# GATv2 pass: both ends of an edge summed in PSUM, scores made as rows

## The chip, the cores and the metric

One core of one Trainium2 chip runs the whole program. The metric is the device time of one execution in microseconds (us); the time before is the median of three runs.

## The reference

Four graph layers follow one another on 6250 nodes of 128 features and 100000 edges sorted by destination: GAT, GCN, PNA and GATv2, each on the layer norm and relu of the rows. The change is in GATv2, whose reference is:

```python
x_l = x @ W_l + b_l
x_r = x @ W_r + b_r
h = x_l[src] + x_r[dst]
h = jnp.where(h >= 0, h, NEG_SLOPE * h)          # NEG_SLOPE = 0.2
e = h @ att
e_max = jax.ops.segment_max(e, dst, num_segments=n)
alpha = jnp.exp(e - e_max[dst])
denom = jax.ops.segment_sum(alpha, dst, num_segments=n)
out = jax.ops.segment_sum((alpha / denom[dst])[:, None] * x_l[src], dst, num_segments=n)
```

## The kernel before

Edges are cut into steps of at most 128 edges whose destinations lie in one tile of 128 nodes. Eight steps are a group, and there are 104 groups (832 steps). Each layer has a pass over the groups and a stage between the passes that makes the next layer's table in DRAM.

**Data of the pass.** For each step GpSimd gathers 128 rows of the table of x_l (`gather_step`, L898) into `G`, four groups deep; a row has 129 numbers, x_l and a last one, 0.2 att x_l. x_r stays on the chip, negated, as `XR3n`, and is split at the start into three bf16 parts, `XR`. ScalarE makes for each group a bf16 matrix `ST` of ones and zeros that says which node of the tile each edge ends in (`node_slots`, L1514: a square, L1520, and a relu, L1523), and VectorE makes the same the other way round as `S` (`onehots`, L1602).

**One group, in its written order.** `destinations` (L1684) multiplies the parts of x_r of the step's tile by `ST`: three bf16 passes a step into `NX`, in halves of four steps, h0 and h1. The tile's number is read into a register. ScalarE copies `NX` to `NXS` (L1528). `turn` (L1697) transposes the gathered rows into `GT`. `larger` (L1584) takes the maximum of the two on VectorE, `LZ`, so that the destinations never have to be added. `edge_scores` (L1705) multiplies each step's `LZ`, as 128 weight columns, by the one column 0.8 att and gives columns of scores; `columns_out` (L1628) adds the gathered last column; `step_scores` (L1712) transposes the eight columns to rows. VectorE scans the rows for running maxima (L1596, L1599), `last_of_steps` (L1716), `over_steps` (L1606) and `before_steps` (L1720) carry the maxima from step to step, `maxima` (L1618) gives the differences; ScalarE takes exponentials (L1532, L1534); `turn_weights` (L1724) turns them into columns; ScalarE weights the gathered rows (`RH`, L1543); `sums` (L1732) multiplies them by `S`, and VectorE adds the result to the accumulator (L1648).

**What sets the order.** Every engine runs its own list in the order written, and semaphores tie the lists together. TensorE's list for group k works on three groups at once:

```python
step_scores(k)
sums(k - 1, b + 1, range(0, 3))
last_of_steps(k)
destinations(k + 1, b + 1, tiles, 1)
turn(*nxt, 1)
before_steps(k, b)
sums(k - 1, b + 1, range(3, GROUP))
turn(*then, 0)
turn_weights(k)
edge_scores(k + 1)
destinations(k + 2, b, tiles, 0)
```

ScalarE's list (L1551) is: the copy of half h1 of group k+1, `node_slots` of group k+2, the exponentials and the weighted rows of group k, the copy of half h0 of group k+2. GpSimd issues the eight gathers of a group, each behind one wait on work of two to four groups earlier (L1472 to L1488). SyncE loads the masks. The stage before the pass multiplies each tile by the two weight matrices (L2626, L2628) and VectorE writes x_l to the table's rows and the negated x_r (L2708, L2710).

Of the kernel before, what the change touches and what calls it, by code (L numbers as in the profile page):

```python
# [17 lines left out]
P = 128  # L18
D = 128
# [7 lines left out]
GROUP = 8  # L27
# [24 lines left out]
def whole_program_tensors(nc, ctx):  # L52
# [34 lines left out]
    sb("W3", [D, 2 * D + 1], F32)  # L87
    sb("b3", [P, 2 * D + 1], F32)
    sb("att", [D, 1], F32)
    sb("bias3", [P, D], F32)  # L90
    for name, shape, dt in (
# [9 lines left out]
        ("tab3", (TILES * P, D + 1), F32),  # L101
# [106 lines left out]
def build_steps(nc, g, x, src, dst, w, H0, XPA, lo_f, hi_f):  # L208
    with ExitStack() as ctx:
        def sb(name, shape, dt):  # L210
# [73 lines left out]
            (g["W3"][:, 0:D], w["L3_gnn_W_l"]), (g["W3"][:, D + 1:2 * D + 1], w["L3_gnn_W_r"]),  # L284
            (g["b3"][:, 0:D], w["L3_gnn_b_l"].partition_broadcast(P)),
            (g["b3"][:, D + 1:2 * D + 1], w["L3_gnn_b_r"].partition_broadcast(P)),
# [1087 lines left out]
def gatv2_pass(nc, g, table, minus_xr, ACC, att):  # L1374

# [6 lines left out]
    with ExitStack() as ctx:  # L1382
# [4 lines left out]
        G = sb("G", [P, 4, GROUP, AC + 1])  # L1387
# [7 lines left out]
        NXS = sb("NXS", [P, SLOTS])  # L1395
# [4 lines left out]
        cols = sb("cols", [P, GROUP])  # L1400
# [3 lines left out]
        att_of = sb("att_of", [D, 1])  # L1404
# [9 lines left out]
        GT = ctx.enter_context(nc.psum_tensor("v_GT", [P, SLOTS], F32))  # L1414
        NX = ctx.enter_context(nc.psum_tensor("v_NX", [P, HALF * P], F32))
# [3 lines left out]
        weights, factors = NX[:, 0:GROUP], NX[:, GROUP:2 * GROUP]  # L1419
        scores, columns = ROWS[0:GROUP, 0:P], ROWS[:, P:P + GROUP]  # L1420
        last_row, before = ROWS[0:1, 160:160 + GROUP], ROWS[0:GROUP, 192:193]
# [7 lines left out]
        start = sem("start")  # L1429
        split_step = sem("split_step")  # L1430
# [3 lines left out]
        nx_done = sem("nx_done")  # L1434
        nxs_done = sem("nxs_done")
        gt_done = sem("gt_done")
        lz_done = sem("lz_done")
        columns_done = sem("columns_done")
        cols_in = sem("cols_in")
# [24 lines left out]

        with nc.Block() as block:
# [41 lines left out]
            def _(act):  # L1507
                for j in range(PARTS):
                    tiles = slice(j * per, (j + 1) * per)
                    nc.scalar.copy(XR[:, tiles, 0, :], minus_xr[:, tiles, :]).then_inc(split_step, 1)  # L1510
                    act.wait_ge(acc_done, j + 1)
                    nc.scalar.copy(XR[:, tiles, 1, :], minus_xr[:, tiles, :]).then_inc(split_step, 1)

                def node_slots(k, i, b):  # L1514
# [21 lines left out]
                def weighted_rows(k, b):  # L1536
                    wait_alone(act, r_done, k, stood)
                    wait_alone(act, weights_done, k + 1, stood)
                    nc.scalar.copy(PW[:], NX[:, 0:2 * GROUP]).then_inc(pw_done, 1)
                    wait_alone(act, pw_done, k + 1, stood)  # L1540
                    for s in range(GROUP):
                        wait_alone(act, mm_done, GROUP * (k - 1) + s + 1, stood)
                        nc.scalar.activation(RH[:, s, :], G[:, b, s, 0:AC], ACT.Copy, scale=PW[:, s:s + 1]).then_inc(rh_done, 1)  # L1543
# [3 lines left out]
                destinations(0, 0)  # L1547
                destinations(0, 1)
                destinations(1, 0)

                def body(k, i, b):  # L1551
                    if not is_last(k):
                        destinations(k + 1, 1)
# [4 lines left out]
                    if not (isinstance(k, int) and k >= GROUPS - 2):  # L1558
                        destinations(k + 2, 0)
# [3 lines left out]
            def _(dve):  # L1563
                V = nc.vector
                V.memset(state[:, 0:1], -BIG).then_inc(start, 1)
                V.tensor_copy(nodes, g["iota_row"][:]).then_inc(start, 1)
                V.tensor_scalar(att_of[:], att, 1.0 - SLOPE, None, ALU.mult).then_inc(start, 1)
                for j in range(PARTS):
                    tiles = slice(j * per, (j + 1) * per)
                    dve.wait_ge(split_step, 2 * j + 1)  # L1570
                    V.tensor_tensor(minus_xr[:, tiles, :], minus_xr[:, tiles, :], XR[:, tiles, 0, :], ALU.subtract).then_inc(acc_done, 1)
# [1252 lines left out]
```

## Time and profile before

| | us |
|---|---|
| median of 3 runs (4732.43 to 4742.56) | 4738.97 |
| the profiled execution, its own time | 4735.27 |
| its span, first to last instruction | 4733.5 |
| GATv2 pass, first score product to the last | 3663.6 to 4699.3 |

The profile's page gives for the whole span: TensorE 71% busy, weight loads 61%, VectorE 67%, ScalarE 52%, GpSimd 70%. None is near full, and the pass is a chain of short instructions on five engines, so these shares don't tell what sets the time; the rows below are of the pass itself. Times in a timeline are us from the span's start. A product in f32 is recorded as two TensorE passes, a transpose as one. The granted clock is 1.00 at 2.4 GHz and 0.50 at 1.2 GHz.

### The profile page before, as it was taken

How to read it: one execution, taken by the hardware profiler on the slowest of the kernel's cores; microseconds unless marked ns; L12 is line 12 of the kernel's file. 1: busy time of each engine (PE TensorE's matmuls, PEld its weight loads, DVE VectorE, ACT ScalarE, POOL GpSimd, SP SyncE). 2: the span in 40 equal slices, each digit the busy share in tenths (PEclk: the TensorE clock that was granted, in tenths of full speed). 3: DMA queues.
4: the chain of work that ended last, by engine and by line, in shares of the span. 5: the costliest groups of instructions: out<-in, count | busy, mean ns of one | idle time of the engine just before them, and what ended most of it. 6: DMA issues, size and time to landing. Idle time of an engine off the chain costs nothing. (4 is left out here: it accounts for less than half of the span.)

```text
span 4733.5 us, 95479 instructions
## 1 busy us (share of the span) xinstructions
PE 3339.1 (71%) x21401; PEld 2881.1 (61%) x21402; DVE 3171.7 (67%) x8146; ACT 2448.7 (52%) x5473; POOL 3311.8 (70%) x3507
## 2 busy tenths in 40 slices
PE   4888888887533333444677777777696888888887
PEld 3666666666533333333566666676564777777776
DVE  6888888888533333334577777777656666676677
ACT  5666666665300000000777777777535666666665
POOL 4777777775677777776677777777524677777774
PEclk7555555555755566556799999999897888888887
DMA  7333333332122222211466665666422333333332
GB/s 142 85 86 87 83 86 86 85 86 50 50 52 53 53 52 53 53 52 46 133 186 182 182 185 181 186 185 182 144 62 50 75 79 80 80 80 79 79 80 75
DMA packets 367219, 462.19 MB, mean 98 GB/s; under 512 B 104067, under 2 KB 271235, under 8 KB 367104
## 3 DMA queue, kind: packets, MB, share of 16 engines
q0 software_dynamic: 107648, 226.35, 20.4%
q1 hardware_dynamic: 255344, 232.90, 16.2%
q10 hardware_dynamic: 4112, 1.71, 0.1%
q8 instruction: 36, 0.59, 0.1%
q14 instruction: 79, 0.65, 0.0%
HBM read 327.40 MB, written 134.06 MB: 97 GB/s over the span
## 5 line engine op out<-in xcount | busy, mean ns | idle before, releaser
L898 POOL DMA_INDIRECT e_G<-dr_tab,src_idx x832 | 807.6, 971 | 272.8 <-issue 229.8
L898 POOL DMA_INDIRECT v_G<-dr_tab,src_idx x832 | 793.1, 953 | 264.0 <-issue 231.0
L898 POOL DMA_INDIRECT m_G<-dr_tab,src_idx x832 | 786.9, 946 | 262.8 <-issue 216.1
L1830 POOL DMA_INDIRECT s_G<-dr_tab,chunk_src x784 | 741.4, 946 | 242.0 <-issue 238.7
L1918 PE MATMUL s_OUT<-s_G,s_S 128*128 x1664 | 380.5, 421 | 587.3 <-SPq L1862 559.9
L1918 PEld LDWEIGHTS s_OUT<-s_G,s_S 128*128 128x128 f32 x1664 | 355.1, 325 | 612.5 <-issue 612.5
L1874 DVE TENSOR_TENSOR ACC<-ACC,s_OUT 128x129 f32 x832 | 241.2, 290 | 606.0 <-PE s_OUT L1918 502.2
L1326 PE MATMUL e_OUT<-e_RH,e_S 128*128 128x144 f32 x1664 | 513.1, 477 | 1.9 <-DVE e_RH L1212 1.9
L2369 ACT COPY f_AT<-r_TP 128x512 f32<-128x512 f32 (+1 forms) x13 | 7.2, 555 | 974.9 <-PE r_TP L2391 974.9
L2089 DVE TENSOR_TENSOR ACC<-ACC,m_OUT 128x256 f32 x832 | 347.3, 417 | 224.1 <-PE m_OUT L2171 128.5
L1326 PEld LDWEIGHTS e_OUT<-e_RH,e_S 128*128 128x128 f32 x1664 | 405.9, 327 | 35.3 <-DVE e_RH L1212 18.4
L2170 PE MATMUL m_OUT<-m_G,m_S 128*128 128x128 f32 x1664 | 343.0, 289 | 42.0 <-DVE ACC L2089 41.6
L1648 DVE SCALAR_TENSOR_TENSOR ACC<-ACC,v_R,v_OUT 128x129 f32 x832 | 287.3, 345 | 83.0 <-PE v_OUT L1739 0.8
L2050 ACT COPY m_XB<-m_BK 128x512 f32<-128x512 f32 x416 | 226.9, 587 | 202.8 <-PE m_BK L2154 196.6
L2171 PE MATMUL m_OUT<-m_SQ,m_S 128*128 128x128 f32 x1664 | 330.0, 281 | 0.0
L2145 PE MATMUL m_GT<-eye,m_G 128*128 128x128 f32 x832 | 136.2, 317 | 252.5 <-DMA m_G<-dr_tab,src_idx 200.3
L1238 DVE TENSOR_TENSOR ACC<-ACC,e_OUT 128x144 f32 x832 | 252.8, 304 | 87.0 <-PE e_OUT L1326 1.0
L1739 PE MATMUL v_OUT<-v_RH,v_S 128*128 128x129 f32 x1664 | 309.0, 341 | 1.1 <-ACT v_RH L1543 1.1
L2170 PEld LDWEIGHTS m_OUT<-m_G,m_S 128*128 128x128 f32 x1664 | 263.9, 200 | 66.2 <-DVE ACC L2089 59.1
L1528 ACT COPY v_NXS<-v_NX 128x512 f32<-128x512 f32 x208 | 120.3, 578 | 310.4 <-PE v_NX L1692 302.4
L1085 ACT ACTIVATE e_APART<-iota_row,e_LOC 128x128 bf16<-128x128 f32 x832 | 264.1, 388 | 19.4 <-ACT e_LOC L1081 19.1
L1739 PEld LDWEIGHTS v_OUT<-v_RH,v_S 128*128 128x128 f32 x1664 | 262.8, 240 | 18.5 <-ACT v_RH L1543 11.3
(382 smaller groups left out, 8142.2 us busy)
## 6 DMA issues: line engine op xcount, KB each, us to landing
dr_ends<-m_XB SPq DMA_DIRECT2D x416, 256.0 KB, 3.2
e_LR<-dr_row_loc SPq DMA_DIRECT2D x104, 256.0 KB
m_MS<-dr_row_start SPq DMA_DIRECT2D x104, 256.0 KB
v_LR<-dr_row_loc SPq DMA_DIRECT2D x104, 256.0 KB
e_G<-dr_tab,src_idx POOLq DMA_INDIRECT x832
m_G<-dr_tab,src_idx POOLq DMA_INDIRECT x832
v_G<-dr_tab,src_idx POOLq DMA_INDIRECT x832
s_G<-dr_tab,chunk_src POOLq DMA_INDIRECT x784, 2.5
```

What stands on the lines that cost most here:

```text
L898: pool.indirect_dma_start(out=out, out_offset=None, in_=table, in_offset=bass.IndirectOffsetOnAxis(ap=g["src_idx"][:, step:step + 1], axis ...
L1085: ins = nc.scalar.activation(APART[:, s, :], g["iota_row"][:], ACT.Square, bias=LOC[:, b, s:s + 1], scale=-1.0)
L1238: V.tensor_tensor(dst, dst, OUT[:, s // 3, (s % 3) * AC:(s % 3 + 1) * AC], ALU.add).then_inc(acc_done, 1)
L1326: nc.tensor.matmul(OUT[:, s // 3, (s % 3) * AC:(s % 3 + 1) * AC], S[:, b % 2, s, :], RH[:, b % 2, s, :], start=True, stop=True).then_inc(m ...
L1648: V.scalar_tensor_tensor(dst, dst, R[:, b % 2, s:s + 1], OUT[:, s // 3, (s % 3) * AC:(s % 3 + 1) * AC], ALU.mult, ALU.add).then_inc(acc_do ...
L1739: nc.tensor.matmul(OUT[:, s // 3, (s % 3) * AC:(s % 3 + 1) * AC], S[:, b % 2, s, :], RH[:, s, :], start=True, stop=True).then_inc(mm_done, 1)
L1830: pool.indirect_dma_start(out=G[:, c % (RING * GROUP), 0:D], out_offset=None, in_=table[:, :], in_offset=bass.IndirectOffsetOnAxis(ap=g["c ...
L1874: V.tensor_tensor(dst, dst, OUT[:, b, s // PER, (s % PER) * AC:(s % PER + 1) * AC], ALU.add).then_inc(acc_done, 1)
L1918: ins = nc.tensor.matmul(OUT[:, b, s // PER, (s % PER) * AC:(s % PER + 1) * AC], S[:, b, s, :], G[:, bass.ds(slot, 1), :].rearrange("p o c ...
L2089: V.tensor_tensor(dst, dst, OUT[:, q % 3, (s % 2) * 2 * D:(s % 2 + 1) * 2 * D], ALU.add).then_inc(acc_done, 1)
L2170: nc.tensor.matmul(OUT[:, q % 3, lo:lo + D], S[:, c, s, :], G[:, b, s, :], start=True, stop=True)
L2171: ins = nc.tensor.matmul(OUT[:, q % 3, lo + D:lo + 2 * D], S[:, c, s, :], SQ[:, c, s, :], start=True, stop=True)
```

## The change

x_r is no longer negated. A half of the destinations' products and the gathered rows times the identity go into the same PSUM tile `Z`, which then holds x_l[src] + x_r[dst]. ScalarE makes 0.2 `Z` (`sloped`) where it copied, and VectorE takes the larger of the two. The scores come as rows at once: the weights are eight columns, zero but for att in the step's own column, and `LZ` is streamed; the eight products of a group add up in PSUM. The score columns, their addition, their transpose and the table's last column go. The weights and factors get a PSUM tile of their own, and the score rows two. Half h0 of group k+2 is made in one place of TensorE's list, ahead of `turn_weights(k)`.

```diff
-        ("tab3", (TILES * P, D + 1), F32),
+        ("tab3", (TILES * P, D), F32),
...
-                                pool.wait_ge(cols_in, k - 1)
-                        gather_step(g, pool, table[:, :], G[:, b, s, 1:AC + 1], k * GROUP + s, gathered[b])
+                                pool.wait_ge(sc_done, k - 1)
+                        gather_step(g, pool, table[:, :], G[:, b, s, 1:AC], k * GROUP + s, gathered[b])
...
-                    wait_alone(act, nx_done, 2 * (k - 1), stood)
+                    wait_alone(act, z_done, 2 * (k - 1), stood)
                     nc.scalar.activation(ST[:, c, :], SQ[:], ACT.Relu, bias=g["ones"][:, 0:1], scale=-1.0).then_inc(st_done, 1)
 
-                def destinations(k, h):
-                    wait_alone(act, nx_done, 2 * k + h + 1, stood)
+                def sloped(k, h):
+                    wait_alone(act, z_done, 2 * k + h + 1, stood)
                     wait_alone(act, lz_done, 2 * (k - 1) + h + 1, stood)
-                    nc.scalar.copy(NXS[:, half(h)], NX[:]).then_inc(nxs_done, 1)
+                    nc.scalar.activation(ZS[:, half(h)], Z[:, half(h)], ACT.Copy, scale=SLOPE).then_inc(zs_done, 1)
...
+                V.memset(att_rows[:], 0.0).then_inc(att_cleared, 1)
...
-                V.tensor_scalar(att_of[:], att, 1.0 - SLOPE, None, ALU.mult).then_inc(start, 1)
+                dve.wait_ge(att_cleared, 1)
+                V.tensor_copy(att_rows[:, ::GROUP + 1], att.to_broadcast([D, GROUP])).then_inc(start, 1)
...
-                    dve.wait_ge(nxs_done, 2 * k + h + 1)
-                    dve.wait_ge(gt_done, 2 * k + h + 1)
-                    wait(dve, columns_done, k)
-                    V.tensor_tensor(LZ[:, half(h)], GT[:, half(h)], NXS[:, half(h)], ALU.max).then_inc(lz_done, 1)
+                    dve.wait_ge(zs_done, 2 * k + h + 1)
+                    wait(dve, sc_done, k)
+                    V.tensor_tensor(LZ[:, half(h)], Z[:, half(h)], ZS[:, half(h)], ALU.max).then_inc(lz_done, 1)
...
-                def columns_out(k, b):
-                    dve.wait_ge(columns_done, k + 1)
-                    V.tensor_tensor(cols[:], columns, G[:, b, :, D + 1], ALU.add).then_inc(cols_in, 1)
...
+                def both_ends(k, i, b, tiles, h):
+
+                    pe.wait_ge(st_done, k + 1)
+                    pe.wait_ge(gathered[b], base[b] + 16 * GROUP * (i + 1))
                     wait(pe, lz_done, 2 * (k - 1) + h + 1)
                     for s in range(h * HALF, (h + 1) * HALF):
-                        ins = nc.tensor.transpose(GT[:, s * P:(s + 1) * P], G[:, b, s, 1:D + 1], g["eye"][:])
-                    ins.then_inc(gt_done, 1)
...
+                        cols = slice(s * P, (s + 1) * P)
+                        for part in range(3):
+                            nc.tensor.matmul(Z[:, cols], XR[:, bass.ds(tiles[s], 1), part, :].rearrange("p o d -> p (o d)"),
+                                             ST[:, b % 2, cols], start=(part == 0), stop=False)
+                        ins = nc.tensor.matmul(Z[:, cols], G[:, b, s, 1:AC], g["eye"][:], start=False, stop=True)
+                    ins.then_inc(z_done, 1)
+
+                def edge_scores(k, b):
                     pe.wait_ge(lz_done, 2 * k + 2)
-                    wait(pe, dif_done, k)
+                    wait(pe, dif_done, k - 1)
                     for s in range(GROUP):
-                        ins = nc.tensor.matmul(columns[:, s:s + 1], LZ[:, s * P:(s + 1) * P], att_of[:], start=True, stop=True)
-                    ins.then_inc(columns_done, 1)
-
-                def step_scores(k):
-                    wait_alone(pe, cols_in, k + 1, stood)
-                    nc.tensor.transpose(scores, cols[:], g["eye"][:]).then_inc(sc_done, 1)
+                        ins = nc.tensor.matmul(scores(b), att_rows[:, s * GROUP:(s + 1) * GROUP], LZ[:, s * P:(s + 1) * P],
+                                               start=(s == 0), stop=(s == GROUP - 1))
+                    ins.then_inc(sc_done, 1)
...
-                    if not is_last(k):
-                        pe.wait_ge(nxs_done, 2 * k + 4)
+                    wait(pe, pw_done, k)
                     pe.wait_ge(fac_done, k + 1)
...
-                    step_scores(k)
                     if not is_first(k):
                         sums(k - 1, b + 1, range(0, 3))
                     last_of_steps(k)
                     if not is_last(k):
-                        destinations(k + 1, b + 1, tiles, 1)
-                        turn(*nxt, 1)
+                        both_ends(*nxt, tiles, 1)
                     before_steps(k, b)
                     if not is_first(k):
                         sums(k - 1, b + 1, range(3, GROUP))
                     if not (isinstance(k, int) and k >= GROUPS - 2):
                         tiles = tiles_of(k + 2)
-                        turn(*then, 0)
+                        both_ends(*then, tiles, 0)
                     turn_weights(k)
                     if not is_last(k):
-                        edge_scores(k + 1)
-                    if not (isinstance(k, int) and k >= GROUPS - 2):
-                        destinations(k + 2, b, tiles, 0)
+                        edge_scores(k + 1, b + 1)
...
-                            nc.tensor.matmul(OP[:, 2 * (i % 2), u * (D + 1):(u + 1) * (D + 1)], st.HT[:, i % 2, u, :],
-                                             g["W3"][:, 0:D + 1], start=True, stop=True)
-                            ins = nc.tensor.matmul(OP[:, 2 * (i % 2) + 1, u * D:(u + 1) * D], st.HT[:, i % 2, u, :],
-                                                   g["W3"][:, D + 1:2 * D + 1], start=True, stop=True)
+                            ins = nc.tensor.matmul(both[:, 4 * (i % 2) + u, :], st.HT[:, i % 2, u, :], g["W3"][:], start=True, stop=True)
```

Further parts of the diff: in the weight preparation of the GCN pass, one transpose, two products with att, two small ScalarE copies and the load of b_l go, since the table's last column is no longer made; the stage before the pass adds the bias to x_r without negating it.

## Rows read from the trace of the kernel before

**Rows 1.** Groups by line, 3705.8 to 4669: count | busy us, mean ns | idle before, releaser

```profile
L898 POOL DMA_INDIRECT v_G<-dr_tab,src_idx x770 | 730.1, 948 | 234.7 <-issue 214.0 <-DVE ACC L1648 20.7
...
L1709 PE MATMUL v_ROWS<-v_att_of,v_LZ 128*128 128x1 f32 x1536 | 186.8, 251 | 3.0
...
L1702 PE MATMUL v_GT<-eye,v_G 128*128 128x128 f32 x768 | 131.8, 299 | 1.4 <-DMA v_G<-dr_tab,src_idx 1.2
```

**Rows 2.** Waits, 3705.8 to 4669: who waited for whom, us in total, times, longest

```profile
POOL v_G L898 <- issue: 214.0, 702, 0.3
...
PE v_NX L1728 <- ACT v_fac L1532: 88.6, 89, 1.2
...
POOL v_G L898 <- DVE ACC L1648: 20.7, 68, 0.3
```

**Rows 3.** Windows: stretch, its us, busy us of five engines (count), granted clock, DMA

```profile
4679.40:4688.50 9.10, 7.92 (x70) 6.80 (x70) 7.32 (x21) 6.21 (x15) 3.79 (x5) 1.00 0.40 67
...
4206.20:4207.30 1.10, 0.00 (x0) 0.03 (x1) 1.10 (x3) 1.10 (x3) 0.80 (x1) 1.00 0.33 64
...
4207.70:4209.40 1.70, 1.68 (x16) 1.69 (x16) 1.27 (x5) 1.29 (x5) 1.40 (x2) 1.00 0.79 188
4209.40:4212.90 3.50, 3.50 (x27) 3.25 (x27) 1.68 (x5) 1.92 (x6) 2.59 (x4) 0.51 0.29 73
...
4207.70:4217.60 9.90, 8.77 (x71) 7.95 (x71) 6.98 (x20) 6.29 (x15) 7.46 (x9) 0.83 0.35 83
```

**Rows 4.** Timeline of TensorE, 4679.3 to 4699: start, us, line, tiles, xcount [idle before, releaser]

```profile
4679.41 1.95 PE L1709 MATMUL v_ROWS<-v_att_of,v_LZ 128*128 128x1 f32 x16 [0.18 <-DVE v_LZ L1589]
4681.22 0.83 PE L1692 MATMUL v_NX<-v_ST,v_XR 128*128 128x128 bf16 x12
4681.89 0.27 PE L1714 MATMUL v_ROWS<-eye,v_cols 128*8 128x128 f32 x1
4681.99 0.83 PE L1739 MATMUL v_OUT<-v_RH,v_S 128*128 128x129 f32 x6
4682.76 0.17 PE L1718 MATMUL v_ROWS<-eye,v_running 8*1 8x8 f32 x1
4682.86 1.71 PE L1692 MATMUL v_NX<-v_ST,v_XR 128*128 128x128 bf16 x12
4684.40 0.61 PE L1702 MATMUL v_GT<-eye,v_G 128*128 128x128 f32 x4
...
4685.03 1.38 PE L1739 MATMUL v_OUT<-v_RH,v_S 128*128 128x129 f32 x10
4687.59 0.66 PE L1702 MATMUL v_GT<-eye,v_G 128*128 128x128 f32 x4 [1.17 <-DMA v_G<-dr_tab,src_idx]
4688.17 0.38 PE L1728 MATMUL v_NX<-eye,v_fac 8*128 8x8 f32 x2
...
4688.55 1.95 PE L1709 MATMUL v_ROWS<-v_att_of,v_LZ 128*128 128x1 f32 x16
```

**Rows 5.** Timeline of ScalarE in the same round

```profile
4684.60 0.59 ACT L1528 COPY v_NXS<-v_NX 128x512 f32<-128x512 f32 x1 [1.93 <-PE v_NX L1692]
4685.08 1.15 ACT L1520 ACTIVATE v_SQ<-v_LR,iota_col 128x1024 bf16<-128x1024 bf16 x1
4686.27 1.15 ACT L1523 ACTIVATE v_ST<-v_SQ,ones 128x1024 bf16<-128x1024 bf16 x1
4687.32 0.18 ACT L1532 ACTIVATE v_fac<-v_drop 8x1 f32<-8x1 f32 x1
```

**Rows 6.** Page, groups by line, the whole program: the moments pass's gathers

```profile
L898 POOL DMA_INDIRECT m_G<-dr_tab,src_idx x832 | 786.9, 946 | 262.8 <-issue 216.1
```

**Rows 7.** One line's instructions, L1692: duration ns min/median/max, first and last start

```profile
L1692 PEldq FUSED_REGOPS  x2496: 46/46/51, 3657.6 to 4693.8; - x192
```

**Rows 8.** Groups by line and shape, 3560 to 3626: products of the stage before

```profile
L2626 PE MATMUL f_OP<-W,r_HT 128*128 128x129 f32 x98 | 20.8, 295 | 0.0
```

**Rows 9.** Timeline of GpSimd, 3669 to 3693: the first gather that waits

```profile
3679.87 0.95 POOL L898 DMA_INDIRECT v_G<-dr_tab,src_idx  x1 [7.84 <-ACT v_RH L1543]
```

More of the change, by code:

```diff
@@ L1403, in gatv2_pass @@
         whole = sb("whole", [1, SPAD], BF16)
-        att_of = sb("att_of", [D, 1])
+        att_rows = sb("att_rows", [D, GROUP * GROUP])
         state = sb("state", [1, 4 * GROUP + 1])
@@ L1418, in gatv2_pass @@
         nodes = NODES[:, 0:P]
-        weights, factors = NX[:, 0:GROUP], NX[:, GROUP:2 * GROUP]
-        scores, columns = ROWS[0:GROUP, 0:P], ROWS[:, P:P + GROUP]
-        last_row, before = ROWS[0:1, 160:160 + GROUP], ROWS[0:GROUP, 192:193]
+        weights, factors = WGT[:, 0:GROUP], WGT[:, GROUP:2 * GROUP]
+        last_row, before = ROWS[0:1, 320:320 + GROUP], ROWS[0:GROUP, 352:353]
         gathered = g["gathered"]
@@ L1433, in gatv2_pass @@
         sq_done = sem("sq_done")
-        nx_done = sem("nx_done")
-        nxs_done = sem("nxs_done")
-        gt_done = sem("gt_done")
+        z_done = sem("z_done")
+        zs_done = sem("zs_done")
         lz_done = sem("lz_done")
-        columns_done = sem("columns_done")
-        cols_in = sem("cols_in")
         sc_done = sem("sc_done")
@@ L1463, in half, with scores @@
             return slice(h * HALF * P, (h + 1) * HALF * P)
+        def scores(b):
+            c = b % 2
+            return ROWS[0:GROUP, c * P:(c + 1) * P]
         with nc.Block() as block:
@@ L1538, in weighted_rows @@
                     wait_alone(act, weights_done, k + 1, stood)
-                    nc.scalar.copy(PW[:], NX[:, 0:2 * GROUP]).then_inc(pw_done, 1)
+                    nc.scalar.copy(PW[:], WGT[:, 0:2 * GROUP]).then_inc(pw_done, 1)
                     wait_alone(act, pw_done, k + 1, stood)
@@ L1558, in body @@
                     if not (isinstance(k, int) and k >= GROUPS - 2):
-                        destinations(k + 2, 0)
+                        sloped(k + 2, 0)
                 in_groups_of_four(act, body)
@@ L1595, in maxima_in_steps @@
                     dve.wait_ge(sc_done, k + 1)
-                    V.tensor_tensor_scan(out=running[:], data0=MS[:, c, :], data1=scores, initial=-BIG,
+                    V.tensor_tensor_scan(out=running[:], data0=MS[:, c, :], data1=scores(b), initial=-BIG,
                                          op0=ALU.add, op1=ALU.max).then_inc(running_done, 1)
@@ L1682, in tiles_of @@
                     return load_tiles(nc, mybir.EngineType.PE, g["tile_row"], k * GROUP, GROUP)
-                def destinations(k, b, tiles, h):
-                    if h == 0:
-                        pe.wait_ge(st_done, k + 1)
-                        wait(pe, pw_done, k - 1)
-                    wait(pe, nxs_done, 2 * k + h)
-                    for s in range(HALF):
-                        step = h * HALF + s
-                        for part in range(3):
-                            ins = nc.tensor.matmul(NX[:, s * P:(s + 1) * P],
-                                                   XR[:, bass.ds(tiles[step], 1), part, :].rearrange("p o d -> p (o d)"),
-                                                   ST[:, b % 2, step * P:(step + 1) * P], start=(part == 0), stop=(part == 2))
-                    ins.then_inc(nx_done, 1)
@@ L1705, in edge_scores @@
-                def edge_scores(k):
+                        cols = slice(s * P, (s + 1) * P)
[4 more added lines that the diff above has]
+                    ins.then_inc(z_done, 1)
@@ L1748, in _ @@
                 for h in range(2):
-                    destinations(0, 0, tiles, h)
-                    turn(0, 0, 0, h)
-                edge_scores(0)
+                    both_ends(0, 0, 0, tiles, h)
+                edge_scores(0, 0)
                 tiles = tiles_of(1)
-                destinations(1, 1, tiles, 0)
-                turn(1, 0, 1, 0)
+                both_ends(1, 0, 1, tiles, 0)
                 def body(k, i, b):
@@ L1904, in _ @@
                     if q == BATCHES - 1:
-                        nc.tensor.matmul(FUSED[:, 4 * P - 3:4 * P - 2], WT[:, len(batch(q)), :], g["att"][:], start=True, stop=True)
-                        nc.tensor.matmul(FUSED[:, 4 * P - 2:4 * P - 1], b_l[:].to_broadcast([D, P]), g["att"][:], start=True, stop=True)
                         ins = nc.tensor.matmul(FUSED[:, 4 * P - 1:4 * P], WL[:], b_post[:], start=True, stop=True)
@@ L2454, in pna_to_gatv2 @@
         sem = st.sem
-        mean, sq, T = ACC[:, :, 0:D], ACC[:, :, D:2 * D], ACC[:, :, 0:D + 1]
+        mean, sq, T = ACC[:, :, 0:D], ACC[:, :, D:2 * D], ACC[:, :, 0:D]
         OWN = sb("OWN", [P, RING, CP, D])
@@ L2467, in pna_to_gatv2 @@
         OP = ctx.enter_context(nc.psum_tensor("f2_OP", [P, 4, 512], F32))
+        both = OP[:].rearrange("p b (u c) -> p (b u) c", u=2)
         chain = sem("chain")
@@ L2797, in gnn_kernel @@
         layer_gcn(nc, g, w)
-        with nc.sbuf_tensor("XR3n", [P, TILES, D], F32) as XR:
+        with nc.sbuf_tensor("XR3", [P, TILES, D], F32) as XR:
             layer_pna(nc, g, XR)
```

65 lines of the change are left out of this document (26 added, 39 removed).

## Prediction

> **What bounds the kernel now.** I read four views, in this order. First the groups by line of a steady stretch of the GATv2 pass [rows 1]: GpSimd's gathers. 770 of them are busy for 730.1 us and idle for 234.7, together 964.8 us, so one takes 1.253 us and the eight of a group 10.0 us. Second the waits of that stretch [rows 2]: the gathers' idle time is put down to "issue" in pieces of at most 0.3 us, and the 20.7 put down to VectorE come in pieces of the same 0.3, so GpSimd waits for nobody; TensorE waits for ScalarE's `v_fac` 89 times, 88.6 us in all. Third the timelines of one round, from the first score matmul of one group (L1709) to that of the next [rows 4, 5]. Fourth the granted clock of stretches [rows 3].
>
> The reader is to see two loops that run at nearly the same pace. The gathers need 10.0 us a group. The other loop goes through TensorE, in its written order, and ScalarE: scores, sums, the destinations' half h1, ScalarE's copy, square and relu (`v_ST`), factor, weights, scores. In the round of [rows 4] the clock is 1.00 throughout [rows 3] and it takes 4688.55 - 4679.41 = 9.14 us; of this 0.6 is a wait for a gather (L1702 at 4687.59, idle 1.17; the factor was ready at 4687.50, and L1728 began only at 4688.17). Alone it would take 8.5 to 8.6. An ordinary round, 4207.70 to 4217.60, takes 9.9 at a mean clock of 0.83 [rows 3]; half clock costs it 1.3. So the pass is paced by gathers with almost nothing to spare: what shortens the TensorE loop gains nothing but start and end, and what lengthens it beyond 10.0 is paid about a hundred times.
>
> **The change, part by part.**
>
> Gathers: the row goes from 516 to 512 bytes. The nearest row with 512 bytes is the moments pass: (786.9 + 262.8) / 832 = 1.262 us each [rows 6], no less than 1.253 here [rows 1]. Gain 0; bounds -2 to +2 us over 832.
>
> Score columns: what goes is eight products (16 passes) with 128 weight columns and one streamed column, VectorE's `v_cols` and the transpose L1714. What comes is eight products with 8 weight columns and 128 streamed columns. Before, 16 passes take 4681.22 - 4679.41 = 1.81 us, 0.113 each [rows 4]. No row has f32 passes of this shape; the nearest are the other f32 passes with 128 streamed columns, L1739 with 0.128 (six in 0.77, the end included) and L1702 with 0.135 (four in 0.54) [rows 4]. I take 1.81; bounds 1.7 to 2.1. The destinations' half h0 (0.67) and L1714 (0.10) no longer stand between scores and sums. Sums and the last row then take 4682.86 - 4681.99 = 0.87, and VectorE's scan fits in, since before it ran between L1714 (4681.89) and L1718 (4682.76).
>
> Both ends: a half now holds 12 bf16 passes of the destinations and 8 f32 passes of the gathered rows times the identity, one after the other, where before 12 bf16 passes and 4 transposes of one pass stood apart. In f32 a product with the identity is two passes, as L1709's 1536 for 768 products, while L1702 has 768 transposes in 768 passes [rows 1]. Per pass the streamed time is 0.056 for bf16 (12 in 0.67) and 0.111 to 0.113 for f32 [rows 4]: 12 x 0.056 + 8 x 0.111 = 1.56 us. But the destinations' tile address sits in a register, and each such pass has a register operation of 46 ns in the sequencer [rows 7]. Where the queue was empty before them, 12 such passes took 4684.40 - 4682.86 = 1.54, 0.128 each, at the same clock at which the 12 behind the scores took 0.056 each [rows 4]. Those drew on a lead of 12 x 0.072 = 0.87 us gathered over 16 other passes, so another pass is issued in at most 0.113 - 0.87/16 = 0.06. Both new halves stand behind a wait with an empty queue: 4 x (3 x 0.128 + 2 x 0.06) = 2.0 us. Bounds: 1.56 (no limit by issue) and 1.54 + 0.89 = 2.43 (nothing overlaps).
>
> The trace thus shows two paces of issue at one clock, 0.128 for register-addressed passes from an empty queue and at most 0.06 for others [rows 4, 7]. The Trainium skill, page "TensorE: Matmul & The Clock Gate", section "Wait - 56ns, not 53.3ns?", speaks harder against this change: where the sequencer handles matmuls in microcode, some 62 ns go to each, and that binds where the array's work is shorter. If weight load and matmul cost that each, a pass takes 124 ns (an estimate from that page), a half of 20 passes 2.5 us and the new round at full clock 11.5 instead of the 10.3 that the rows give below. The trace agrees with it for the passes with a register and not for the rest.
>
> The moved half: this is where I see the price. Before, the destinations of group k+2, h0, came last in the body, behind the scores; while ScalarE made `v_ST` of group k+2, TensorE did eight transposes and ten sum passes and then waited for the factor. Now `both_ends(k+2, h0)` needs `v_ST` and stands ahead of `turn_weights(k)` and `edge_scores(k+1)`. `v_ST` can't come sooner: ScalarE starts the copy (now the scaled copy, same shape, 0.59) when half h1 of group k+1 is done, 0.20 after its last issue (4684.40 to 4684.60), and relu ends at 4686.27 + 1.15 = 4687.42 [rows 5]: 3.0 us, and 0.2 to reach TensorE. Under that cover lie ten sum passes, some 1.2 us, so TensorE idles for about 2.0. Queued behind the new wait are the half, the weights (ScalarE's weighted rows wait for them, then the sums) and the next scores (VectorE's scan waits for them). Eight transposes that cost nothing under this cover (1.1 us) become 16 passes on the path.
>
> New round at full clock: scores to last row 2.6, start of the half 0.1, half h1 2.0, ScalarE 3.2, half h0 2.0, factor and weights 0.4 (4688.17 to 4688.55): **10.3 us**. Bounds 9.4 (halves of 1.56) and 11.2 (halves of 2.43). Against 8.6 before, and against the gathers' 10.0.
>
> Clock: before, the clock is 1.00 while TensorE is idle for 1.1 us (4206.20 to 4207.30) and while it runs the 16 one-column passes (4207.70 to 4209.40), and 0.51 right after (4209.40 to 4212.90) [rows 3]. No row shows the new pattern. Bounds: no loss, or the 1.3 of before and a little more. Of the two things that stood before the fall, the one-column passes go and the idle stretch grows from 1.1 to 2.0. I take half, 0.7: **11.0 us a round**.
>
> Rest, each with one answer. VectorE loses `v_cols`; it isn't on the path. GpSimd's last wait changes from `cols_in` to `sc_done` of group k-2, whose scores end some 6 us before TensorE needs the gather (round times 1.8 and 7.9). VectorE's clearing and filling of `att_rows` lies beside the split of XR3n. In the stage before, two products a tile (129 columns in L2626, 128 in L2628) become one of 256 columns, the same streamed columns [rows 8]; 0, within 1 us. The three small products and their load that leave the weight preparation: 0, within 1 us. Start: GpSimd stands for 7.84 us until group 0 is weighted [rows 9]; that chain loses score columns and gains four f32 halves at a low clock: +1, bounds -5 to +5. End: no half follows in the last two groups, and L1714's round trip goes: -2.
>
> Sum, from group 1's scores to those of group 103: 102 rounds x (11.0 - 10.0) = +102, start and end -1, so about +100 us. The profiled execution took 4735.27 (its span 4733.5); that lies 3.7 below the median of the three runs, 4738.97. Forecast 4735.3 + 100 + 3.7 = **4839 us**.
>
> **The rivals.** Given as round, time, chance.
>
> B, full clock: the new pattern keeps 2.4 GHz in nearly all rounds. Round 10.3, 102 x 0.3 = +31: 4769. For it: the 16 passes that stood right before each fall are gone. Against it: 2 us of idling each round. 0.18.
>
> C, not slower: the gathers stay the bound, since a round of at most 10.0 is hidden by them. It needs halves near 1.56 (round 9.4) and at most 0.6 of clock loss. Time 4737. For it: the 0.056 per pass behind the scores. Against it: the 0.128 of half h1 in the very place where both halves now stand. It decides at a round of 10.0. 0.11.
>
> D, the issue or the clock is worse: all 20 passes of a half go at 0.128, or half clock covers half the round. Halves of 2.5 and clock loss 1.3: 10.3 + 2 x 0.5 + 1.3 = 12.6, +265: 5004; from 12.0 on, +204. For it: the 0.128 of [rows 4]; against it: the 0.113 of 16 passes without a register in the same round. 0.09.
>
> E, faster: the gathers stay the bound and the start shrinks by most of GpSimd's 7.84 us, the end by 3: 4728. 0.05.
>
> **How the numbers follow.** Forecast 0.57, 4839, with its own range 4798 (round 10.6) to 4900 (11.6). The range takes in B and the lower half of D, 4745 to 4940, and leaves out C, E and the rest of D, 0.2 in all. Within 0.2% (9.5 us), which is about what a measurement here can tell from no change, is C: 0.11; faster is E: 0.05; slower is the rest: 0.84.
>
> **What would show each step.** Right: GpSimd's gathers wait for VectorE, ScalarE or TensorE instead of "issue"; TensorE's first `v_Z` pass of a half waits for `v_ST` some 2 us a round; the scores begin every 11 us; 16 score passes in 1.8 us; bf16 passes of `v_Z` about 0.12 apart. Wrong: gathers still 1.25 apart without waits (C); no clock below 1.00 in the pass (B); a wait of TensorE elsewhere, for `v_LZ` or `v_running`, which I have covered by VectorE's order.

## The result, and the profile after

The changed kernel takes 4968.1 us (median of 9 runs, 4949.1 to 4993.0) against 4735.8 of the kernel before on the same chip: a ratio of 1.0486, 95% interval 1.0466 to 1.0507. It is slower by 232 us; the forecast of 4839 lies 103 above the 4735.8, and its range ended at 4940. The profiled execution of the change took 4933.8, less than any of the nine; where its rounds are used below, this is kept apart.

Groups by line of the changed kernel, in a stretch that holds 770 gathers as in [rows 1] (its end lies 200 us later); the columns are those of [rows 1]:

```profile
L898 POOL DMA_INDIRECT v_G<-dr_tab,src_idx x770 | 728.0, 945 | 435.6 <-PE v_ROWS L1691 228.6 <-issue 164.2 <-DVE ACC L1641 22.6
...
L1682 PE MATMUL v_Z<-v_ST,v_XR 128*128 128x128 bf16 x2309 | 296.4, 231 | 207.8 <-ACT v_ST L1519 164.0 <-DVE v_LZ L1586 39.4 <-issue 2.5
...
L1691 PE MATMUL v_ROWS<-v_LZ,v_att_rows 128*8 128x128 f32 x1546 | 240.3, 323 | 0.0
```

A gather costs what it did, 945 ns against 948, and its row of 512 bytes brings next to nothing. But GpSimd now stands still for 228.6 us until scores (L1691) are made; in [rows 2] it waited for nobody. The 770 gathers take 1163.6 us instead of 964.8, and the gathers are no longer the bound. TensorE's first pass of a half waits 164.0 us for `v_ST`. The waits of the same stretch give the counts:

```profile
POOL v_G L898 <- PE v_ROWS L1691: 228.6, 96, 4.8
...
POOL v_G L898 <- issue: 164.2, 538, 0.4
PE v_Z L1682 <- ACT v_ST L1519: 164.0, 77, 2.4
...
PE v_Z L1682 <- DVE v_LZ L1586: 39.4, 19, 2.1
```

The 77 and the 19 are the same place, half h0 of 96 groups, 2.1 us each: what the half needs of VectorE is `v_LZ` of half h0 one group earlier, which ended 4.0 us or more before in each of groups 8 to 99; where the profile names `v_LZ`, it is the semaphore's next step, for half h1, that came last.

Next a round at full clock, TensorE's timeline from one group's scores to the next's:

```profile
4243.14 1.91 PE L1691 MATMUL v_ROWS<-v_LZ,v_att_rows 128*8 128x128 f32 x16
4244.98 0.94 PE L1717 MATMUL v_OUT<-v_RH,v_S 128*128 128x129 f32 x6
4245.85 0.17 PE L1697 MATMUL v_ROWS<-eye,v_running 8*1 8x8 f32 x1
4246.02 0.48 PE L1682 MATMUL v_Z<-v_ST,v_XR 128*128 128x128 bf16 x3
4246.33 0.44 PE L1684 MATMUL v_Z<-eye,v_G 128*128 128x128 f32 x2
4246.61 0.33 PE L1682 MATMUL v_Z<-v_ST,v_XR 128*128 128x128 bf16 x3
4246.77 0.44 PE L1684 MATMUL v_Z<-eye,v_G 128*128 128x128 f32 x2
...
4248.03 0.16 PE L1701 MATMUL v_ROWS<-eye,v_state 1*8 1x1 f32 x1
4248.13 1.38 PE L1717 MATMUL v_OUT<-v_RH,v_S 128*128 128x129 f32 x10
4251.55 0.48 PE L1682 MATMUL v_Z<-v_ST,v_XR 128*128 128x128 bf16 x3 [2.04 <-ACT v_ST L1519]
...
4253.56 0.38 PE L1706 MATMUL v_WGT<-eye,v_fac 8*128 8x8 f32 x2
...
4253.94 0.49 PE L1691 MATMUL v_ROWS<-v_LZ,v_att_rows 128*8 128x128 f32 x3
```

and ScalarE in the same round:

```profile
4248.32 0.60 ACT L1524 ACTIVATE v_ZS<-v_Z 128x512 f32<-128x512 f32 x1 [1.59 <-PE v_Z L1684]
4248.81 1.14 ACT L1516 ACTIVATE v_SQ<-v_LR,iota_col 128x1024 bf16<-128x1024 bf16 x1
4250.16 1.15 ACT L1519 ACTIVATE v_ST<-v_SQ,ones 128x1024 bf16<-128x1024 bf16 x1 [0.21 <-ACT v_SQ L1516]
```

The order is the forecast one: scores, sums, half h1 (4246.02), ScalarE's copy, square and relu while TensorE idles 2.04 us, half h0 (4251.55), weights, scores: 10.80 us, where [rows 4] has 9.14. Windows of this round, of one at a lower clock, and of the whole stretch (columns as in [rows 3]):

```profile
4243.14:4253.94 10.80, 8.76 (x80) 7.41 (x78) 6.86 (x18) 6.18 (x15) 7.45 (x8) 1.00 0.28 71
4279.99:4294.20 14.21, 12.02 (x78) 9.56 (x77) 6.96 (x19) 6.18 (x15) 7.58 (x8) 0.74 0.22 56
3705.80:4869.00 1163.20, 952.64 (x7414) 784.81 (x7413) 662.27 (x1754) 593.85 (x1443) 727.79 (x770) 0.89 0.25 66
```

Rounds last from 10.7 to 14.3 us. In 18 of the 92 rounds of groups 8 to 99, in runs of three or four, the clock is 0.74 to 0.75, half clock lies on the scores (3.51 us instead of 1.84) and on half h0, and the round takes 13.9 to 14.3.

### The profile page after: what moved, and what is told of

Its sections match the earlier page's. It is cut to its first block and busy times, and to the rows that moved or that the text cites. A ratio compares the mean times of both kernels' runs of the same rounds, so it can differ in the third digit from the quotient of the medians.

```text
span 4932.0 us, 96189 instructions
## 1 busy us (share of the span) xinstructions
PE 3438.3 (70%) x22026; PEld 2908.1 (59%) x22027; DVE 3159.8 (64%) x8043; ACT 2447.0 (50%) x5471; POOL 3309.8 (67%) x3507
## 5 line engine op out<-in xcount | busy, mean ns | idle before, releaser
L1682 PE MATMUL v_Z<-v_ST,v_XR 128*128 128x128 bf16 x2496 | 319.5, 231 | 245.8 <-ACT v_ST L1519 174.8
L1682 PEld LDWEIGHTS v_Z<-v_ST,v_XR 128*128 x2496 | 227.0, 103 | 294.0 <-issue 267.8
L1684 PE MATMUL v_Z<-eye,v_G 128*128 128x128 f32 x1664 | 400.1, 325 | 0.0
L1684 PEld LDWEIGHTS v_Z<-eye,v_G 128*128 128x128 f32 x1664 | 278.5, 210 | 0.0
```

What stands on the lines that cost most here:

```text
L1682: nc.tensor.matmul(Z[:, cols], XR[:, bass.ds(tiles[s], 1), part, :].rearrange("p o d -> p (o d)"), ST[:, b % 2, cols], start=(part == 0), ...
L1684: ins = nc.tensor.matmul(Z[:, cols], G[:, b, s, 1:AC], g["eye"][:], start=False, stop=True)
```

## The experiments

Theory T is that of the prediction: TensorE's path now holds a wait for ScalarE's `v_ST` and the halves behind it, and half clock is added to that. R1 puts the price on TensorE's added passes wherever they stand, R2 on the gather's new wait for the scores. The experiments ran on three other chips, on which the kernel before took 4732.1 us (e1 to e4), 4735.3 (e5, e7 to e9) and 4731.6 (e10, e11). Ratios are to the kernel before on the same chip; a difference from the change's 4968.1 is one of medians on two chips, and up to 4 us of it may be the chip's.

**e1_half_behind.** Half h0 goes back behind the scores.

```diff
-                        both_ends(*then, tiles, 0)
                     turn_weights(k)
                     if not is_last(k):
                         edge_scores(k + 1, b + 1)
+                    if not (isinstance(k, int) and k >= GROUPS - 2):
+                        both_ends(*then, tiles, 0)
```

> The changed kernel with one thing undone: half h0 of group k+2 (12 destination passes and 8 identity passes) stands again at the end of the body, behind the next scores, where the kernel before had its destinations. Nothing else is changed. Theory T (the price is a half behind v_ST on TensorE's path, then half clock): the half's 2.0 us still lie on the path, but behind the scores, where VectorE's scan and the lead of the issue cover 0.2 to 0.6 of them; ScalarE's chain to the factor (3.3) stays. Full-clock round 1.84 + 1.7 + 0.9 + 0.1 + 2.0 + 0.1 + 3.3 + 0.4 = 10.3 instead of 10.75 to 10.95, so about 50 us less than the changed kernel, 4880 to 4930 if the clock is as in the change. Theory M (the position of the half is the whole price): back to 4737. Theory R1 (TensorE's added passes are the price wherever they stand): no change, 4935 to 4970.

4864.2 us, ratio 1.0282 (1.0264 to 1.0299): 104 less than the change. Its TensorE timeline in a round at full clock:

```profile
4232.53 1.91 PE L1691 MATMUL v_ROWS<-v_LZ,v_att_rows 128*8 128x128 f32 x16
4234.37 0.34 PE L1682 MATMUL v_Z<-v_ST,v_XR 128*128 128x128 bf16 x3
...
4236.16 0.84 PE L1717 MATMUL v_OUT<-v_RH,v_S 128*128 128x129 f32 x6
...
4242.39 0.35 PE L1706 MATMUL v_WGT<-eye,v_fac 8*128 8x8 f32 x2 [2.02 <-ACT v_fac L1528]
...
4242.84 0.38 PE L1691 MATMUL v_ROWS<-v_LZ,v_att_rows 128*8 128x128 f32 x2
```

10.31 us from scores to scores, the shortest round here and the 10.3 of theory T; the mean is 11.35, at a clock of 0.90. The time is 16 below T's range, which begins at 4880. M, the position alone, falls, and so does R1. The row of L1706 shows why the position gives back only part: TensorE no longer waits for `v_ST`, but it waits the same 2.02 us for the factor, since the same square and relu stand ahead of it in ScalarE's list.

**e2_slots_first.** ScalarE's list alone is changed.

```diff
-                    if not is_last(k):
-                        sloped(k + 1, 1)
                     if not (isinstance(k, int) and k >= GROUPS - 2):
                         node_slots(k + 2, i + (b + 2) // 4, (b + 2) % 4)
+                    if not is_last(k):
+                        sloped(k + 1, 1)
```

> The changed kernel with two calls of ScalarE exchanged: the square and relu that make v_ST of group k+2 stand ahead of the scaled copy of group k+1's half h1, instead of behind it. TensorE's order and work stay as in the change. Theory T: v_ST is there before TensorE comes to half h0, so the wait for it (2.0 to 2.4 us a round at full clock) goes; the round is scores 1.84 + sums 0.87 + 0.13 + half h1 2.0 + 0.1 + five steps of sums 1.3 + half h0 2.0 + weights 0.4 = 8.6 at full clock and at most 9.9 with the clock loss of the kernel before, so the gathers (10.0) are the bound again: 4725 to 4765. Theory R1 (the added f32 and register-addressed passes are the price wherever they stand): TensorE has the same passes, so at most a tenth of the loss comes back, over 4900. Theory R2 (the gather's new wait for the scores): over 4900 too.

4723.2 us, ratio 0.9981 (0.9971 to 0.9991), 2 below T's range: the whole loss is gone, with every added pass, and the gather's wait, still in place. R1 and R2 fall. Groups by line, then windows, then the waits:

```profile
L898 POOL DMA_INDIRECT v_G<-dr_tab,src_idx x770 | 727.0, 944 | 234.7 <-issue 225.5 <-DVE ACC L1641 9.1
```

```profile
3705.80:4669.00 963.20, 844.71 (x7422) 714.32 (x7421) 663.62 (x1762) 591.29 (x1446) 727.03 (x770) 1.00 0.30 79
```

```profile
PE v_Z L1682 <- DMA v_G<-dr_tab,src_idx: 100.3, 95, 1.5
```

The gathers' row is that of [rows 1] again, with nothing but issue behind it; TensorE waits for them 1.05 us a round, and the clock of the stretch is 1.00. This version is 245 us below the change and 0.19% below the kernel before (0.09% to 0.29%). Hardly any of that 0.19% is in the rounds. In the profiled executions, from start to end: from the scores of group 1 to those of group 103 they take 9.98 us each against 10.01, 2.7 us less in all; 4.0 less go to the first group, and 7.4 less to the stages ahead of the pass, which differ by that much between runs of the same code (first scores at 3656.3 here, at 3662.9 in the change).

**e3_fill.** Work in the idle stretch.

```diff
+                        for _ in range(7):
+                            nc.tensor.matmul(WGT[:, P:2 * P], g["eye"][:], g["eye"][:], start=True, stop=True)
                         both_ends(*then, tiles, 0)
```

> The changed kernel with seven f32 products of the identity with itself (14 passes, 1.55 us at full clock) added between the last five steps of sums and half h0, where TensorE waits for v_ST for 2.1 us; they write columns of v_WGT that nothing reads. Theory T, in its part on the clock (about 1.2 us of a round of 12.0 is lost at the lower granted clock, which follows the idle stretch): the idle stretch shrinks to 0.6 us, the granted clock of the stretch rises from 0.89 to 0.97 or more, the round falls to 10.8 to 11.0: 4815 to 4850. Rival: the clock falls for the dense work behind the wait, not for the idling; then the clock stays at 0.89 or falls and the time stays at 4935 to 4970 or rises by up to 40. R1 and R2: no change or slower by the added passes.

4827.3 us, ratio 1.0199 (1.0182 to 1.0216): 141 less than the change, by adding work. The window:

```profile
3705.80:4669.00 963.20, 903.18 (x7943) 785.63 (x7942) 603.14 (x1595) 540.03 (x1308) 658.48 (x699) 1.00 0.28 72
```

The clock is 1.00, and the round 10.97 on the mean. The waits of the same stretch:

```profile
PE v_Z L1682 <- ACT v_ST L1519: 29.9, 52, 0.8
...
PE v_Z L1682 <- DVE v_LZ L1586: 15.4, 35, 0.5
```

Half h0 still waits in each of 87 rounds, so the fill lies beside ScalarE's chain and lengthens nothing, and this is the change's path without clock loss. The path costs 4827.3 - 4732.1 = 95 us, both on the same chip; the other 137 of the 232 are half clock, 1.34 us a round.

**e4_wait_older.** `pool.wait_ge(sc_done, k - 1)` becomes `k - 2`.

> The changed kernel with the last wait of a group's gathers one group older: sc_done of k-2 instead of k-1 (k as the wait counts it), as if the buffer were free a group sooner. Only this wait is changed, and the rows of the buffer are still read by the time they are overwritten at no other place than the scores' own group, which the wait for v_LZ already covers. Theory T: the gathers only follow TensorE's loop; the wait moves to the next thing of the same loop and the time stays within 15 us of the changed kernel. Theory R2 (the gathers come late because of this wait and hold up TensorE): most of the loss comes back, below 4800.

4965.1 us, ratio 1.0487 (1.0466 to 1.0508), 3 below the change. GpSimd waits as long, for the next thing of the same loop:

```profile
POOL v_G L898 <- ACT v_RH L1539: 188.5, 76, 3.7
```

where the change has 189.0 for the scores (80 times) in the same stretch, 3705.8 to 4669. R2 falls here too.

**e5_fixed_tile, e8_fill_fixed.** The register is taken out of the address: every step reads tile 0, and the two kernels leave out the step's own tile. e8 adds the fill of e3.

```diff
-                            nc.tensor.matmul(Z[:, cols], XR[:, bass.ds(tiles[s], 1), part, :].rearrange("p o d -> p (o d)"),
+                            nc.tensor.matmul(Z[:, cols], XR[:, 0:1, part, :].rearrange("p o d -> p (o d)"),
```

> The changed kernel with the destination passes reading tile 0 of the split x_r by a fixed address instead of the edge step's own tile by a register (so every edge takes its x_r from tile 0: that part of the computation is changed). As many passes and columns as in the change. Theory T, in its part on the issue (0.128 us for a register-addressed pass from an empty queue): a half falls from 2.0 us to 1.56 (12 x 0.056 + 8 x 0.111), the round at full clock from 10.73 to 9.85; with the clock loss of the change (1.2 on the mean) 11.1: 4840 to 4890. Rival: every pass is issued at about 0.1 whether its address is in a register or not; then the halves stay at 2.0 and the time at 4935 to 4990.

> Both edits together: the fixed tile (every edge takes its x_r from tile 0, which changes that part of the computation) and the seven f32 identity products in the idle stretch before half h0, which brought the granted clock of the stretch to 1.00 and the changed kernel to 4827. Theory T: the clock stays at 1.00, and halves of 1.56 take the rounds from 10.73 to 11.7 (mean 11.04) to a mean of 10.15, so 4735 + 102 x 0.15: 4735 to 4765, next to the gathers' pace. Rival (the register is not what sets the issue): 4820 to 4830, as with the fill alone.

e5 is inconclusive by its time: 4848 to 4959 in four runs (median 4913.9; ratio 1.0331, 1.0259 to 1.0403, without the longest), the longer the lower the clock of the whole run (0.740 to 0.758); the median lies between the two theories. e8, at clock 1.00, lies between them too, but without that spread: 4785.9, ratio 1.0108 (1.0091 to 1.0125), 41 below e3 where T wanted 62 to 92 and the rival nothing. One half of e8:

```profile
4184.35 0.34 PE L1682 MATMUL v_Z<-v_ST,v_XR 128*128 128x128 bf16 x3 [0.28 <-ACT v_ST L1519]
4184.53 0.44 PE L1684 MATMUL v_Z<-eye,v_G 128*128 128x128 f32 x2
4184.81 0.33 PE L1682 MATMUL v_Z<-v_ST,v_XR 128*128 128x128 bf16 x3
4184.97 0.44 PE L1684 MATMUL v_Z<-eye,v_G 128*128 128x128 f32 x2
4185.25 0.33 PE L1682 MATMUL v_Z<-v_ST,v_XR 128*128 128x128 bf16 x3
...
4186.23 0.38 PE L1706 MATMUL v_WGT<-eye,v_fac 8*128 8x8 f32 x2
```

It takes 1.88 us, not 1.56. Each step of five passes takes 0.44 with or without a register; only the first three bf16 passes differ, 0.18 here and 0.31 in the change (4246.02 to 4246.33). So within a half registers cost 0.14, behind an empty queue, and nothing once passes are queued. That is not all: two halves make 0.28, and the mean round is 0.44 shorter than in e3 (10.53 against 10.97). Of the rest, 0.11 lies between the end of relu and the first pass of half h0 (0.18 here, 0.29 in e3), and 0.06 ahead of half h1. The edit takes out nothing but the register, so this is its price as well; how it comes about is not shown.

**e7_moved_in_before.** The half is moved in the kernel before; weights and factors go to free columns of `NODES`.

```diff
                         turn(*then, 0)
+                        destinations(k + 2, b, tiles, 0)
                     turn_weights(k)
                     if not is_last(k):
                         edge_scores(k + 1)
-                    if not (isinstance(k, int) and k >= GROUPS - 2):
-                        destinations(k + 2, b, tiles, 0)
```

> The kernel before with one thing moved: the destinations' half h0 of group k+2 (12 bf16 passes) stands ahead of the weights and of the next scores, as both ends do in the change; weights and factors get columns of another tile for it. Score columns, transposes and the extra table column stay. Theory T (the moved half puts v_ST on TensorE's path): full-clock round 1.81 + 0.1 + 0.9 + half h1 1.54 + 0.1 + ScalarE 3.2 + half h0 1.54 + 0.4 = 9.6, TensorE waits about 2 us a round for v_ST, half clock costs up to 1.3, so a mean round of 10.3 to 10.9: 4765 to 4830. Theory R1 (the f32 identity passes and row scores are the price): the passes of the kernel before are unchanged, so no change, 4725 to 4745.

4840.0 us, ratio 1.0223 (1.0206 to 1.0240). R1 falls: without one pass added, moving the half costs 105 us. But it isn't T as it was sized: the time is 10 above its range, and the wait isn't 2 us a round.

```profile
PE v_NX L1691 <- ACT v_ST L1523: 25.3, 37, 1.1
```

```profile
3705.80:4669.00 963.20, 896.90 (x6088) 766.37 (x6087) 615.27 (x1676) 536.49 (x1305) 656.54 (x697) 0.77 0.29 72
```

The clock is 0.77 against 0.83 in the kernel before; TensorE's sums and transposes at half clock fill most of the time in which it would wait for `v_ST` (ten passes of sums take 2.52 us at 4244.12, 1.38 at 4254.64). The round is 11.04 on the mean; how the price divides between wait and clock was not separated.

**e9_fill_nx.** Eight passes in the wait for the factor, in the kernel before.

```diff
                         pe.wait_ge(nxs_done, 2 * k + 4)
+                        for _ in range(4):
+                            nc.tensor.matmul(NX[:, P:2 * P], g["eye"][:], g["eye"][:], start=True, stop=True)
                     pe.wait_ge(fac_done, k + 1)
```

> The kernel before with four f32 products of the identity with itself (8 passes, 0.9 us at full clock) added where TensorE waits for the factor; they write columns of v_NX that nothing reads. It tests what bounded the kernel before. Theory T (the gathers' 10.0 us a group, with TensorE's half clock hidden behind them): the granted clock of the pass rises from about 0.85 to 0.95 or more and the time stays at 4725 to 4740. Rival (TensorE's loop at the lower clock was the bound): rounds of 8.6 to 9.1 become possible and the time falls to 4650 to 4700.

4753.6 us, ratio 1.0036 (1.0022 to 1.0051). Both theories miss: the clock stays at 0.83 and the time rises by 18. The window of the kernel before, that of e9, and the wait that was filled (88.6 us in 89 pieces in [rows 2]):

```profile
3705.80:4669.00 963.20, 847.86 (x6721) 746.09 (x6721) 672.10 (x1850) 594.82 (x1440) 728.77 (x770) 0.83 0.33 80
```

```profile
3705.80:4669.00 963.20, 921.64 (x7342) 822.05 (x7340) 660.08 (x1813) 583.68 (x1413) 715.18 (x755) 0.83 0.30 78
```

```profile
PE v_NX L1730 <- ACT v_fac L1532: 0.3, 2, 0.2
```

In the kernel before, the idling for the factor is not what stands behind its half clock, and its TensorE loop has no 0.9 us to spare. The next two kernels follow from this.

**e10_fill_one_column.** The fill of e3 with one streamed column.

```diff
+                        for _ in range(7):
+                            nc.tensor.matmul(WGT[:, P:P + 1], g["eye"][:], g["eye"][:, 0:1], start=True, stop=True)
                         both_ends(*then, tiles, 0)
```

> The fill of the earlier run again (seven f32 products, 14 passes, in the idle stretch before half h0), but each product streams one column of the identity instead of 128. A pass of one column takes as long as one of 128 in the scores of the kernel before (0.113 us each), so TensorE is as busy as with the other fill. Theory I (the clock falls because TensorE idles before half h0): the same as the other fill, clock 1.00 in the stretch and 4820 to 4835. Theory S (with one-column passes the clock falls as it does in the kernel before, where 16 of them stand ahead of most falls): the clock stays at 0.89 or below and the time at 4930 to 5000.

4957.0 us, ratio 1.0476 (1.0458 to 1.0493): theory S. The window:

```profile
3705.80:4669.00 963.20, 906.16 (x7045) 771.08 (x7044) 534.11 (x1414) 478.40 (x1160) 583.95 (x620) 0.87 0.24 64
```

TensorE is as busy as in e3 (906 us of the 963 against 903), what is left of the idling before half h0 is about as short (0.64 us a round against 0.52), and the clock is 0.87 where e3 has 1.00.

**e11_wide_scores.** The kernel before, with its score passes streaming 128 equal columns.

```diff
-        scores, columns = ROWS[0:GROUP, 0:P], ROWS[:, P:P + GROUP]
+        scores, columns = ROWS[0:GROUP, 0:P], ROWS[:, 2 * P:2 * P + GROUP]
...
-                        ins = nc.tensor.matmul(columns[:, s:s + 1], LZ[:, s * P:(s + 1) * P], att_of[:], start=True, stop=True)
+                        ins = nc.tensor.matmul(ROWS[:, 2 * P + s:3 * P + s], LZ[:, s * P:(s + 1) * P], att_of[:].to_broadcast([P, P]), start=True, stop=True)
```

> The kernel before with its 16 score passes streaming 128 equal columns (the attention vector broadcast) instead of one; every product but the last is overwritten in all columns but its first, so the scores are the same. The score columns move to free columns of the same tile for it. Everything else is the kernel before. Theory S: the granted clock of the pass rises from 0.83 to 0.95 or more, and the time stays at 4725 to 4740, since the gathers' 10.0 us a group are the bound. Theory I (the clock falls because TensorE idles for the factor): the clock stays at 0.83 and the time at 4735 or some us above.

4733.2 us, ratio 1.0003 (0.9994 to 1.0013), and the clock is 0.99 where the kernel before has 0.83 in the same stretch, as in the ordinary round of [rows 3]:

```profile
3705.80:4669.00 963.20, 814.59 (x6720) 681.79 (x6720) 668.88 (x1849) 594.99 (x1441) 729.44 (x768) 0.99 0.34 80
```

```profile
PE v_GT L1702 <- DMA v_G<-dr_tab,src_idx: 112.5, 91, 1.7
```

So half clock in the kernel before came with its one-column passes, and nearly all of it lay behind the gathers: without it TensorE waits 112.5 us for them instead of 1.2, and the time is the same within 0.1%.

## Why the prediction went wrong in size

**What bounded the kernel before: held.** e11 takes half clock away and the time stays; e9 lengthens TensorE's loop and the time rises at once. Both are what "almost nothing to spare" behind 10.0 us of gathers means: at full clock TensorE's loop waits some 1.2 us a round for the gathers (e11), and half clock had used that up. Rival C, which needed a round of at most 10.0, found its case only in e2.

**The gathers, the score passes: held. Start and end: right in sum, by luck.** 945 ns against 948; 1.84 us for the scores against 1.81. Start and end are -1.6 against -1, but the start was forecast at +1 and the end at -2, and the first group measured -1.35, the end -0.2: two misses of some 2 us that cancel.

**The moved half: held as the mechanism, though the lever is another.** The 2.0 to 2.2 us of waiting for `v_ST` are there. What decides, though, is not where TensorE's half stands but that ScalarE's square and relu stand between the copy of half h1 and whatever TensorE needs next: with the half back in its place the factor waits for them (e1), with the two ahead of the copy nothing does (e2). The prediction named `v_ST` as unable to come sooner; in the written order it can't, but by one exchange of two calls it can.

**Both ends, 2.0 us a half: the number held, its working didn't.** The step "4 x (3 x 0.128 + 2 x 0.06)" failed. The runs show 4 x 0.445 for streaming (three bf16 passes of 0.056, an f32 pass of 0.165 behind them, one of 0.112), 0.14 for the register at the start and 0.1 for the end: 2.01 (4251.55 to 4253.56). That 2.0 came out is luck. The bound of 1.56 was not reached even without a register (1.88 in e8): in every step the first f32 pass behind bf16 takes 0.165 and not 0.112. The sign "bf16 passes of `v_Z` about 0.12 apart" held for the first two passes of a half alone. The Trainium skill, page "TensorE: Matmul & The Clock Gate", section "Wait - 56ns, not 53.3ns?", against which the prediction weighed this, gives 55.6 ns from start to start for 128 columns at 2.4 GHz, and the trace agrees with its 0.056 for the queued bf16 passes; of the 62 ns of microcode, which the prediction doubled to an estimate of 124 for weight load and matmul, it shows something alike only in the first two passes of a half, 0.124 each. The round that the prediction worked out from that estimate is 10.3 and two halves longer by 0.5, 11.3 and not 11.5.

**The full-clock round: mis-sized, 10.3 forecast, 10.97 measured (e3).** By segments, means over groups 8 to 99 of e3: scores to the start of half h1 3.05 against 2.7; half h1 2.02 against 2.0; ScalarE with the start of half h0 3.58 against 3.2; half h0 2.02 against 2.0; weights 0.37 against 0.4 (11.04 in all; over all rounds 10.97). Half of the first gap is every fourth round, of groups 8, 12 to 96, in which it takes 3.6 around L1697. These are the rounds in which the loop, written four groups at a time, begins anew, and the one round read in [rows 4] isn't one. The waits of e3's stretch have 21 of TensorE for VectorE's `v_running`, 7.3 us in all, and 21 of `v_Z` for "issue", 6.1 us, about one of each in such a round; why is not shown. In the other rounds the segment takes 2.8 to 3.0, in part because six passes of sums take 0.87 behind the scores and not the 0.77 of [rows 4]. The second is mostly hand-overs, in the change's round 0.29 from L1701 to ScalarE's copy, 0.21 between square and relu (0.04 in [rows 5]), 0.24 from relu to TensorE. In us: 95 against the forecast's 31.

**The clock: mis-sized, 0.7 forecast, 1.34 measured.** The step is "I take half, 0.7". Half clock costs 1.0 us a round in the profiled execution (11.98 less 10.97) and 1.34 by the medians: 137 us against 71. The two misses, 64 and 66 by the medians, make up the 129 between 4839 and 4968. In the profiled executions, of which the change's was a short one, the round is the larger miss. Of what the prediction knew, one half was right: taking the one-column passes away does lift the clock (e11: 0.83 to 0.99). But with the 2 us of idling that the change adds the clock still falls (0.89); filled with 128-column passes (e3) it doesn't, nor with the 1.05 us of e2. Bounding the loss by "the 1.3 of before and a little more" held, 1.34, though the 1.3 came from another pattern, which is luck; halving it because one of two causes goes was a guess. Of the rivals, D (from 12.0 on, +204) came closest in time, for its clock and not for its issue; B, full clock, is what e3 then made of the change.

## What to carry to other kernels

When a step is moved on one engine, look at the order of the engine that feeds it before pricing the move: here two calls of ScalarE exchanged took back some 240 us, and left a version 0.2% below the kernel before. Bound the price of a new idle stretch of TensorE by the whole clock loss that the same trace already shows for another pattern, not by a part of it, and try a fill. And a round read from one timeline should be set against the mean of all rounds, with the hand-overs between engines (0.2 to 0.3 us each) as terms of their own.

## What the runs showed of the hardware that was not expected

Added work made the kernel faster: 14 passes more a group, 141 us less (e3). The same number of passes, issued as far apart (0.11 us), with one streamed column instead of 128 leave the clock at 0.87 (e10), and 16 score passes that take 128 columns instead of one lift it from 0.83 to 0.99 at no cost in time (e11): at 0.11 us a pass that streams one column took as long as one that streams 128, and in both kernels the clock fell with it. The Trainium skill, page "TensorE: Matmul & The Clock Gate", section "A second HAM failure mode: psum-queue depth-cycling", tells of a clock that swings between its two levels where TensorE idles briefly between groups of matmuls. The trace agrees with it for the changed kernel, where e3's fill ended the swings. It doesn't for the kernel before, where e9's fill left the clock at 0.83, nor for e10, whose clock swings with hardly more idling than in e3.
